# A Mamba-2 mixer with routed experts on one core: pair products behind the work beside, exponential into SBUF, streamed expert weights

## The chip, the cores and the metric

One core of a Trainium2 chip runs the whole kernel. Its engines are TensorE (PE; PEld is its weight load), VectorE (DVE), ScalarE (ACT), GpSimd (POOL) and the queue that issues transfers (SP). The metric is the device time of one execution in microseconds (us). Before: 733.5 us, the median of three runs (730.05 to 734.57).

## The reference

x has 4 sequences of 256 rows of 256. First a Mamba-2 mixer with 64 heads of 64 channels in 8 groups, a state of 128, is added to x and normed:

```
proj = x @ W_in                               # gate 4096, conv part 6144, dt 64
hbc  = silu(conv1d(proj[conv part], 4 taps) + b)        # x, B, C
Y    = (C B^T * exp(segsum(dt * A))) @ (x * dt) + D * x # as one causal product
g    = Y * silu(gate);  out = (g * rsqrt(mean(g^2 by group)) * norm_weight) @ W_out
x1   = layernorm(x + out)
```

Then experts, for each sequence b: 32 routing weights from the mean of x1, and with them

```
v   = sum over experts (routing * mask) * (x1 @ w_v^T)    # 64 channels
w_o = sum over experts routing * o_weights                # 64 x 256
out = layernorm(x1 + v @ w_o)
```

## The kernel before, in words

Tokens are the 1024 rows. The mixer goes group by group. A **group** has 4 channel tiles of x, one of B, one of C (12 **units**: a tile and half of the tokens) and 4 of gate (8 units). A unit is six products on TensorE (`unit`, L364 to L395; the line of the products is L393), since x and weights are split into a high and a low part. ScalarE takes the newest tap (`first_tap`) and the oldest into a buffer `shifted` (`oldest_tap`, four buffers), VectorE adds the two middle taps (`taps`, L809), and GpSimd adds the buffer (`add_oldest`, L1158).

A group has 4 sequences of 4 head pairs, so 16 **steps** q. In each, TensorE makes a pair's cumulative differences in the bank `lmat` (`differences`, L436 and L438), ScalarE takes the exponential in place (L720), VectorE multiplies with the scores into `mix` in SBUF (`mixing`, L838), TensorE multiplies with x * dt (`mixed`, L452 and L457), and VectorE adds D * x (`take_y`, L847). Causality is in the differences: rows of `cs_l` and `cs_s` hold a large number above the diagonal (**mask rows**), set once at the start.

The order is written out by hand. The table `BESIDE` (L53) says what else a step does for this or the next group: "u" a unit of the next group, "x0", "x1" transposes of x for the next sequence, "s" scores, "q" sums of squares, "oa", "ob" the output projection of a sequence (`project_out`, L478) in two halves. Steps 0 to 11 have x, x, s and three units in each four; steps 12 and 14 project sequences 0 and 1. In TensorE's step the differences of pair q come first, then `mixed` of pair q-1, then the work beside.

GpSimd runs for each sequence the gate multiply (`gate_y`, L1166), which waits for y of the fourth pair, and two sums of squares; in step 12 the root of sequence 0 (`root`, L1179) stands behind the gate multiply of sequence 2, and VectorE's `take_out` (L863) needs the root. The two banks `misc` are used in turn: a use waits until the one before the last has been read.

The last group has no next group and puts differences in turn into `lmat` and `proj`. Behind it come the norm, the routing (small operations on VectorE) and the **tail**: the weights of 32 experts, loaded 64 rows at a time on 128 partitions, are summed with the routes (L610), the values are made (L620), the summed w_o is transposed (L628), and eight output products (L637) are added to x1 on VectorE (L1114) and normed.

The start: GpSimd sets constants, low parts, and in `set_rows` (L1251 to L1267) the mask rows of both buffers, then its first `add_oldest`. The queue SP loads the first cumulative sums when these are stored and the rows are set.

## Time and profile before

| | |
|---|---|
| runs | 730.05, 734.57, 733.5 us |
| profiled execution | 732.6 us, span 730.8 us, mean clock 0.937 |
| PE busy | 634.7 us (87%) |
| DVE busy | 444.8 us (61%) |
| ACT busy | 395.0 us (54%) |
| POOL busy | 377.8 us (52%) |

The span runs from the first to the last instruction. A busy share is an average over the start (about 76 us), seven groups of about 76 us with a next group, the last group and the tail. What one change is worth depends on which engine has no gap in the stretch that it touches. The granted clock is a share of TensorE's full 2.4 GHz. Matmul rows count passes: a product in fp32 has two.

### The profile page before, as it was taken

What the parts mean: (1) busy time and instruction counts of PE and PEld (TensorE: products, weight loads), DVE (VectorE), ACT (ScalarE), POOL (GpSimd) and SP (SyncE); (2) the same over time, 40 slices, a digit from 0 to 9 for tenths busy, and PEclk for the clock granted to TensorE, in tenths of its full rate; (3) what the DMA queues carried; (4) which work ended last, traced back from release to release, by engine and by line L of the source; (5) the groups of instructions that cost most, each with busy time, mean ns of one, the idle gap of its engine ahead of it and who ended that gap; (6) DMA issues with size and microseconds to landing.
All of it is one profiled execution on the core that took longest, in us unless ns stands there. A gap on an engine that the chain in (4) does not pass through costs nothing.

```text
span 730.8 us, 10597 instructions
## 1 busy us (share of the span) xinstructions
PE 634.7 (87%) x3480; PEld 449.8 (62%) x3480; DVE 444.8 (61%) x764; ACT 395.0 (54%) x522; POOL 377.8 (52%) x287
## 2 busy tenths in 40 slices
PE   5357899999998899988998899899999998984795
PEld 3235456765676567855784568656765676563793
DVE  4387587358742985288626873687358743975105
ACT  6366464766565655766466746665766556521001
POOL 6974576617581666446653666275717661452001
PEclk9868799999999999999999999999999999997556
DMA  6102020003000200021000200020001046000001
GB/s 247 47 1 55 7 102 3 3 2 105 3 3 2 104 4 3 1 71 37 3 1 5 102 4 1 3 103 3 3 0 34 3 96 137 4 1 1 0 1 58
DMA packets 11973, 24.89 MB, mean 34 GB/s; under 512 B 5912, under 2 KB 9368, under 8 KB 10392
## 3 DMA queue, kind: packets, MB, share of 16 engines
q1 hardware_dynamic: 11928, 24.25, 10.9%
q8 instruction: 33, 0.54, 0.3%
q14 instruction: 12, 0.10, 0.1%
HBM read 22.21 MB, written 2.03 MB: 33 GB/s over the span
## 4 chain that ended last, share of the span: by engine, by line
PE 53%; DVE 24%; issue 9%; ACT 6%; POOL 5%; DMA 2%; DVEq 1%; SPq 1%; ACTq 0%; POOLq 0%
PE proj L393 17%; PE misc L478 15%; DVE mix_all L838 8%; DVE conv L809 6%; PE misc L610 4%; ACT lmat L720 3%; PE yps L457 3%; DVE xdt L824 3%; PE lmat L393 3%; PE yps L452 3%; PE misc L407 3%; DVE y_all L847 3%; PE lmat L436 2%; POOL y_all L1166 1%; PE misc L467 1%
## 5 line engine op out<-in xcount | busy, mean ns | idle before, releaser
L1158 POOL TENSOR_TENSOR conv<-conv,shifted 128x506 f32<-128x506 f32 x96 | 125.9, 1314 | 132.2 <-DVE conv L809 131.6
L838 DVE TENSOR_TENSOR mix_all<-lmat,score 128x768 f32<-128x768 f32 x120 | 114.5, 954 | 91.2 <-ACT lmat L720 90.8
L393 PE MATMUL proj<-x_hi,w_hi 128*128 128x512 f32 x280 | 125.2, 447 | 20.0 <-DVE conv L809 18.6
L720 ACT ACTIVATE lmat<-lmat 128x768 f32<-128x768 f32 x120 | 95.6, 797 | 69.7 <-PE lmat L438 67.3
L809 DVE SCALAR_TENSOR_TENSOR conv<-proj,taps,conv 128x510 f32<-128x510 f32 (+1 forms) x152 | 113.0, 744 | 15.5 <-ACT shifted L672 12.8
L478 PE MATMUL misc<-wo_nw,y_all 128*128 128x256 f32 x512 | 120.3, 384 | 0.0
L393 PE MATMUL proj<-x_hi,w_lo 128*128 128x512 f32 x280 | 112.7, 402 | 0.0
L393 PE MATMUL proj<-x_lo,w_hi 128*128 128x512 f32 x280 | 111.8, 399 | 0.0
L1166 POOL TENSOR_TENSOR y_all<-y_all,gate 128x1024 f32<-128x1024 f32 x32 | 75.7, 2367 | 68.3 <-DVE y_all L847 68.3
L661 ACT ACTIVATE conv<-proj,taps 128x512 f32<-128x512 f32 x76 | 59.1, 777 | 91.9 <-PE proj L393 91.6
L478 PEld LDWEIGHTS misc<-wo_nw,y_all 128*128 128x128 f32 x512 | 96.2, 191 | 20.0 <-issue 3.5
L393 PEld LDWEIGHTS proj<-x_hi,w_hi 128*128 128x128 f32 x280 | 54.0, 193 | 42.4 <-DVE conv L809 21.3
L457 PE MATMUL yps<-mix_all,xdt 128*64 128x256 f32 x512 | 77.4, 381 | 0.0
L436 PE MATMUL lmat<-cs_l,cs_s 102*128 102x512 bf16 x120 | 47.0, 391 | 33.4 <-DVE mix_all L838 26.8
L847 DVE SCALAR_TENSOR_TENSOR y_all<-conv,dnw,yps 128x256 f32<-128x256 f32 x128 | 60.4, 472 | 2.2 <-PE yps L457 2.0
L393 PEld LDWEIGHTS proj<-x_hi,w_lo 128*128 128x128 f32 x280 | 53.9, 193 | 12.7
L686 ACT ACTIVATE gate<-proj 128x512 f32<-128x512 f32 x64 | 38.0, 595 | 40.8 <-PE proj L393 40.8
L452 PE MATMUL yps<-mix_all,xdt 128*64 128x128 f32 x512 | 56.5, 299 | 3.8 <-DVE mix_all L838 3.8
L393 PEld LDWEIGHTS proj<-x_lo,w_hi 128*128 128x128 f32 x280 | 54.4, 194 | 8.2
L672 ACT ACTIVATE shifted<-proj,taps 128x506 f32<-128x506 f32 x76 | 51.0, 672 | 13.4 <-POOL conv L1158 13.4
L863 DVE SCALAR_TENSOR_TENSOR acc<-misc,rstd,acc 128x256 f32<-128x256 f32 x64 | 27.9, 477 | 47.4 <-PE misc L478 46.5
L824 DVE TENSOR_TENSOR xdt<-misc,dt_tok 128x512 f32<-128x512 f32 x64 | 43.1, 684 | 16.1 <-PE misc L407 16.0
(165 smaller groups left out, 926.5 us busy)
## 6 DMA issues: line engine op xcount, KB each, us to landing
w_raw<-w_in SPq DMA_DIRECT2D x8, 1280.0 KB, 5.6
wo_raw<-w_out SPq DMA_DIRECT2D x8, 512.0 KB, 5.8
conv<-w_v SPq DMA_DIRECT2D x4, 512.0 KB, 8.3
w_raw<-w_o SPq DMA_DIRECT2D x4, 512.0 KB, 16.2
conv<-xT SPq DMA_DIRECT2D x1, 1024.0 KB, 4.9
acc<-x_rows SPq DMA_DIRECT2D x1, 1024.0 KB, 7.3
cs_l<-cs_l_dram SPq DMA_DIRECT2D x64, 9.0 KB
cs_s<-cs_s_dram SPq DMA_DIRECT2D x64, 6.0 KB
```

What stands on the lines that cost most here:

```text
L393: mm = pe.matmul(unit_bank(n, u), lhsT=w[:, j, k, :], rhs=x[:, k, half * HALF:(half + 1) * HALF], start=(i == 0), stop=(i == len(parts) - 1))
L436: pe.matmul(banks[:, 0:2 * SEQ], lhsT=s_rows[:, p, 0, :], rhs=l_rows[:, p, 0:2, :, :].rearrange("r c i l -> r (c i l)"), start=True, stop= ...
L452: pe.matmul(yp[i * HD:(i + 1) * HD, P:SEQ], lhsT=xdt[b % 2][:, 1, ch], rhs=mix[q % 2][:, 2, i, :], start=True, stop=False, skip_group_chec ...
L457: mm = pe.matmul(yp[i * HD:(i + 1) * HD, 0:SEQ], lhsT=xdt[b % 2][:, 0, ch], rhs=mix[q % 2][:, 0:2, i, :], start=False, stop=True, skip_gro ...
L478: mm = pe.matmul(misc_bank("oa", b)[:, t * DM:(t + 1) * DM], lhsT=y[Y_BUF[b]][:, j, t * P:(t + 1) * P], rhs=wo_nw[:, j, :], start=(j == 0) ...
L720: act.activation(pair, pair, ACT.Exp, scale=-1.0).then_inc(exp_done, 1)
L809: ins = dve.scalar_tensor_tensor(out=dst[:, :, s:SEQ], in0=src[:, :, 0:SEQ - s], scalar=taps_of[k][:, j, TAPS - 1 - s:TAPS - s], in1=dst[: ...
L824: dve.tensor_tensor(xdt[b % 2][:, c, :].rearrange("p (h c) -> p h c", h=HG), src, dts, ALU.mult).then_inc(misc_free, 1)
L838: dve.tensor_tensor(mix[q % 2][:, :, :, :], pair_banks(q, last).rearrange("p (c i l) -> p c i l", c=3, i=2), score[b % 2][:, :].rearrange( ...
L847: ins = dve.scalar_tensor_tensor(out=y[Y_BUF[b]][:, p, :], in0=conv_tile(k, p)[:, b * SEQ:(b + 1) * SEQ], scalar=dnw[k][:, 0, p:p + 1], in ...
L1158: pool.tensor_tensor(dst, dst, src, ALU.add).then_inc(conv_done, 1)
L1166: pool.tensor_tensor(y[Y_BUF[b]][:, :, :], y[Y_BUF[b]][:, :, :], gv, ALU.mult).then_inc(gated, 1)
```

## The change

- **Order.** `mixed` of pair q-1 stands behind the work beside in TensorE's step, and of the last pair behind the first unit that follows. VectorE's step is mixing, the work beside, taps, and y last. `differences` waits for the exponential two banks back and no longer for the mixing.
- **Exponential.** ScalarE writes it to `mix` in SBUF, and the mixing multiply works there in place. ScalarE waits in addition until TensorE has read the buffer.
- **Mask rows.** VectorE clears `cs_l` (as words) and copies the mask in, GpSimd sets ones and the select. GpSimd's set-up starts with the mask; its first scaling of w_out stands behind the first additions.
- **Tail.** The routes, 32 columns padded with zeros, are the weights that stand, and the expert weights stream in 16 products of 512 columns into four column groups. The sums are copied, w_v is transposed by eight, w_o is selected with columns of the identity into rows by 16 products of 256, and values and outputs contract over 128 rows, of which half are padding.

```diff
-            sp.wait_ge(rows_set, ROWS_SET)
+            sp.wait_ge(rows_set, 2 * 3)
+            sp.wait_ge(mask_rows, 2 * 2)
...
                 if last:
                     if q == 1:
                         pe.wait_ge(gate_done, GATE_U * GROUPS)
-                    pe.wait_ge(mix_done, QS * g + q)
-                else:
-                    pe.wait_ge(mix_done, QS * g + q + 1)
+                    pe.wait_ge(exp_done, QS * g + q - 1)
+                elif q >= 1 or not isinstance(g, int) or g >= 1:
+                    pe.wait_ge(exp_done, QS * g + q)
...
                             differences(g, q)
                         elif q + 1 < QS:
                             differences(g, q + 1, True)
-                        mixed(g, q - 1)
                     elif not project:
                         differences(g, 1, True)
                     for what, i in BESIDE[q]:
@@ -520,14 +523,16 @@
                             sum_squares(g, i)
                         else:
                             project_out(g, i, ("oa", "ob").index(what))
+                    if q >= 1:
+                        mixed(g, q - 1)
...
-                mixed(g, QS - 1)
                 if not project:
+                    mixed(g, QS - 1)
...
                 units(2 * SPLIT_T, 1)
+                mixed(g, QS - 1)
                 project_out(g, BATCH - 2, 0)
...
-            for w, src, dst in ((0, wv_sb, misc[0]), (1, wo_sb, misc[1])):
+            for w, src, banks in ((0, wv_sb, misc), (1, wo_sb, [lmat[:, 0, :], lmat[:, 1, :]])):
+                for m in range(EHQ // 2):
+                    j = 32 * (m % 4)
+                    mm = pe.matmul(banks[m // 4][j:j + 32, :], lhsT=route[:, w, :, :].rearrange("p q b -> p (q b)"),
+                                   rhs=src[:, 2 * m:2 * m + 2, :].rearrange("p h c -> p (h c)"), start=True, stop=True)
+                mm.then_inc(tail_pe, 1)
+
+            pe.wait_ge(tail_a, 1)
+            pe.wait_ge(tail_v, V_ROUTE + 3)
+            for k in range(KT):
+                for a in range(2):
+                    for x in range(2):
+                        mm = pe.transpose(proj[:, k, (2 * a + x) * P:(2 * a + x + 1) * P],
+                                          packed[0][:, a, x * DM + k * P:x * DM + (k + 1) * P], ident[:, :])
+            mm.then_inc(wv_turned, 1)
+            pe.wait_ge(tail_a, 2)
+            pe.wait_ge(tail_v, V_ROUTE + 4)
+            for b in range(BATCH):
+                for a in range(2):
+                    for x in range(2):
+                        n = 32 * (2 * a + x)
+                        mm = pe.matmul(misc[b // 2][n:n + 32, (b % 2) * DM:(b % 2 + 1) * DM],
+                                       lhsT=ident[:, b:P:BATCH], rhs=packed[1][:, a, x * DM:(x + 1) * DM],
+                                       start=True, stop=True)
+                if b % 2 == 1:
+                    mm.then_inc(wo_turned, 1)
+            pe.wait_ge(tail_a, 3)
+            pe.wait_ge(tail_v, V_ROUTE + 5)
+            for b in range(BATCH):
                 for k in range(KT):
-                    for h in range(EHQ):
-                        c0 = (k * EHQ + h) * QUART * BATCH
-                        mm = pe.matmul(dst[:, c0:c0 + QUART * BATCH], lhsT=src[:, h, k * P:(k + 1) * P],
-                                       rhs=route[:, w, :, :], start=True, stop=True)
-                mm.then_inc(tail_pe, 1)
-
-            for b in range(BATCH):
-                if b == 0:
-                    pe.wait_ge(tail_a, 1)
-                if b >= 2:
-                    pe.wait_ge(tail_a, 1 + b - 1)
-                for k in range(KT):
-                    mm = pe.matmul(proj[0:EH, b % 2, 0:SEQ], lhsT=wvT[:, k, :, b],
+                    mm = pe.matmul((lmat, proj)[b // 2][:, b % 2, 0:SEQ], lhsT=wvT[:, k, :, b],
                                    rhs=x1T[:, k, b * SEQ:(b + 1) * SEQ], start=(k == 0), stop=(k == KT - 1))
                 mm.then_inc(tail_pe, 1)
-                if b == 1:
-
-                    pe.wait_ge(tail_v, V_ROUTE + 3)
-                    for bb in range(BATCH):
-                        for k in range(KT):
-                            mm = pe.transpose(lmat[0:EH, bb // 2, (bb % 2) * DM + k * P:(bb % 2) * DM + (k + 1) * P],
-                                              woT[:, k, :, bb], ident[:, :])
-                    mm.then_inc(wo_turned, 1)
...
                     act.wait_ge(l_ready, QS * g + q + 1)
+                    act.wait_ge(y_ready, QS * g + q + 1)
                     pair = pair_banks(q, not project)
-                    act.activation(pair, pair, ACT.Exp, scale=-1.0).then_inc(exp_done, 1)
+                    act.activation(mix_all[:, q % 2, :], pair, ACT.Exp, scale=-1.0).then_inc(exp_done, 1)
...
             act.wait_ge(tail_pe, 3)
-            act.activation(wvT[:, :, :, :].rearrange("p k h b -> p (k h b)"), misc[0][:, :], ACT.Copy) \
-                .then_inc(tail_a, 1)
+            act.activation(packed[0][:, 0, :], misc[0][:, :], ACT.Copy).then_inc(tail_a, 1)
+            act.wait_ge(tail_pe, 4)
+            act.activation(packed[1][:, 1, :], lmat[:, 1, :], ACT.Copy).then_inc(tail_a, 1)
+            act.wait_ge(wv_turned, 1)
+            act.activation(wvT[:, 0, :, :].rearrange("p n b -> p (n b)"), proj[:, 0, :], ACT.Copy).then_inc(tail_a, 1)
...
-            def mixing(g, q, last):
+            def mixing(g, q):
 
                 b = q // PAIRS
                 if q % PAIRS == 0:
                     dve.wait_ge(misc_free, misc_no(g, "s", b) + 3)
                 dve.wait_ge(exp_done, QS * g + q + 1)
                 dve.tensor_tensor(
-                    mix[q % 2][:, :, :, :], pair_banks(q, last).rearrange("p (c i l) -> p c i l", c=3, i=2),
+                    mix[q % 2][:, :, :, :], mix[q % 2][:, :, :, :],
                     score[b % 2][:, :].rearrange("p (c l) -> p c l", c=3).unsqueeze(2).to_broadcast([P, 3, 2, P]),
                     ALU.mult).then_inc(mix_done, 1)
 
...
-                dve.wait_ge(y_ready, QS * g + q + 1)
+                dve.wait_ge(y_ready, QS * g + q + 3)
...
-                    mixing(g, q, not project)
+                    mixing(g, q)
                     if q >= 1:
-                        if ("ob", 0) in BESIDE[q - 1]:
-                            take(q - 1)
-                            take_y(g, k, q - 1)
-                        else:
-                            take_y(g, k, q - 1)
-                            take(q - 1)
+                        take(q - 1)
                         all_taps(q - 1)
+                        take_y(g, k, q - 1)
                     if q == 14 and not project:
                         x1_stats(0)
+                take(QS - 1)
                 take_y(g, k, QS - 1)
-                all_taps(QS - 1)
-                take(QS - 1)
...
+            dve.memset(var[1][:, :], 0.0).then_inc(y_ready, 2)
 
             chain(dve.memset(carry[:, :], 1.0))
             chain(dve.memset(carry.rearrange("h (t l) -> h t l", l=P)[:, :, 0:1], 0.0))
-            for k in range(2):
-                dve.memset(cs_s[k][:, :, :, :], 1.0).then_inc(rows_set, 1)
-
+            def clear_rows(k):
+
+                dve.memset(cs_l[k][:, :, :, :, :].rearrange("r p c i l -> r (p c i l)").bitcast(F32), 0.0) \
+                    .then_inc(rows_zero, 1)
+                dve.memset(cs_s[k][:, :, :, :], 1.0).then_inc(s_ones, 1)
+                dve.wait_ge(rows_zero, k + 1)
+                dve.wait_ge(mask_step, 3)
+                for c in (0, 2):
+                    dve.tensor_copy(cs_l[k][0:MASK_ROWS, :, c, :, :],
+                                    two_of[:, :].unsqueeze(1).unsqueeze(1).to_broadcast([MASK_ROWS, PAIRS, 2, P])) \
+                        .then_inc(mask_rows, 1)
+
+            clear_rows(0)
             dve.wait_ge(x_hi_done, 1)
             dve.tensor_tensor(x_lo[:, 0, :], x_raw[:, 0, :], x_hi[:, 0, :].bitcast(F32), ALU.subtract) \
                 .then_inc(x_lo_done, 1)
+            clear_rows(1)
             dve.wait_ge(w_hi_done, 1)
...
+            dve.wait_ge(tail_pe, 3)
+            tail(dve.tensor_copy(packed[0][:, 1, :], misc[1][:, :]), wait=False)
             dve.wait_ge(tail_pe, 4)
-            tail(dve.tensor_copy(woT[:, :, :, :].rearrange("p k h b -> p (k h b)"), misc[1][:, :]), wait=False)
-            dve.wait_ge(wo_turned, 1)
-            tail(dve.tensor_copy(wo_b[:, :, :].rearrange("h (a b) d -> h a (b d)", a=2), lmat[0:EH, :, :]), wait=False)
-            assert tv[0] == V_ROUTE + 4
+            tail(dve.tensor_copy(packed[1][:, 0, :], lmat[:, 0, :]), wait=False)
+            dve.wait_ge(wv_turned, 1)
+            tail(dve.tensor_copy(wvT[:, 1, :, :].rearrange("p n b -> p (n b)"), proj[:, 1, :]), wait=False)
+            for a in range(2):
+                dve.wait_ge(wo_turned, a + 1)
+                tail(dve.tensor_copy(wo_b[:, 2 * a:2 * a + 2, :].rearrange("p b d -> p (b d)"), misc[a][:, :]), wait=False)
...
+            def set_ones(k):
+
+                pool.wait_ge(rows_zero, k + 1)
                 for i, r in enumerate(HEAD_ROW):
-                    pool.wait_ge(rows_set, done + 1 + i)
                     pool.memset(cs_l[k][r:r + 2 * NPART, :, :, i, :], 1.0).then_inc(rows_set, 1)
-                pool.wait_ge(mask_step, 3)
-                for i, c in enumerate((0, 2)):
-                    pool.wait_ge(rows_set, done + 3 + i)
-                    pool.tensor_copy(cs_l[k][0:MASK_ROWS, :, c, :, :],
-                                     two_of[:, :].unsqueeze(1).unsqueeze(1).to_broadcast([MASK_ROWS, PAIRS, 2, P])) \
-                        .then_inc(rows_set, 1)
...
+                pool.wait_ge(s_ones, k + 1)
+                below = cs_s[k][0:MASK_ROWS, :, :, :].rearrange("r p c s -> r (p c) s")
+                pool.affine_select(out=below, in_=below, compare_op=ALU.is_ge, fill=0.0,
                                    base=-2, pattern=[[0, 2 * PAIRS], [1, P]], channel_multiplier=-2).then_inc(rows_set, 1)
-
+                pool.wait_ge(rows_set, 3 * k + 3)
+
+            set_ones(0)
             pool.wait_ge(x_hi_done, KT)
             pool.tensor_tensor(x_lo[:, 1, :], x_raw[:, 1, :], x_hi[:, 1, :].bitcast(F32), ALU.subtract) \
                 .then_inc(x_lo_done, 1)
             pool.wait_ge(w_lo_done, 1)
             split_lo(0, 1)
-            scale_out_weights(0, 0, 0)
-            set_rows(0)
-            set_rows(1)
-            pool.wait_ge(rows_set, ROWS_SET)
+            pool.wait_ge(w_lo_done, 2)
+            set_ones(1)
+            pool.wait_ge(rows_set, 2 * 3)
```

TensorE in a group, from the differences of pair 12 to the products of pair 11 (mix_all is `mix`, yps the bank of a pair, L478 the output projection). Before:

```order
L436 MATMUL lmat<-cs_l,cs_s 128x512 [waits mix_done]
L438 MATMUL lmat<-cs_l,cs_s 128x256
L452 MATMUL yps<-mix_all,xdt 64x128 [waits y_free,mix_done]
L452 MATMUL yps<-mix_all,xdt 64x128
L457 MATMUL yps<-mix_all,xdt 64x256 x2
L399 REGISTER_ALU
L478 MATMUL misc<-wo_nw,y_all 128x256 [waits wo_scaled,misc_free]
L478 MATMUL misc<-wo_nw,y_all 128x256 x7
```

and now:

```order
L440 MATMUL lmat<-cs_l,cs_s 128x512 [waits exp_done,cs_loaded1]
L442 MATMUL lmat<-cs_l,cs_s 128x256
L403 REGISTER_ALU
L482 MATMUL misc<-wo_nw,y_all 128x256 [waits wo_scaled,misc_free]
L482 MATMUL misc<-wo_nw,y_all 128x256 x7
L449 REGISTER_ALU
L456 MATMUL yps<-mix_all,xdt 64x128 [waits y_free,mix_done]
L456 MATMUL yps<-mix_all,xdt 64x128
L461 MATMUL yps<-mix_all,xdt 64x256 x2
```

The projection stood behind the products of pair 11 and stands ahead of them, and the differences wait for exp_done where they waited for mix_done.

VectorE, one step with x and taps, from a mixing multiply to the next (conv<-proj are taps, y_all is y, xdt is x * dt). Before:

```order
L838 TENSOR_TENSOR mix_all<-lmat,score 128x768 [waits exp_done]
L847 SCALAR_TENSOR_TENSOR y_all<-conv,dnw,yps 128x256 [waits y_ready]
L824 ISA [waits misc_ready]
L824 TENSOR_TENSOR xdt<-misc,dt_tok 128x512
L805 REGISTER_ALU
L809 SCALAR_TENSOR_TENSOR conv<-proj,taps,conv 128x2x255 [waits old_tap]
L809 SCALAR_TENSOR_TENSOR conv<-proj,taps,conv 128x2x254 [waits tap_step]
```

and now:

```order
L858 TENSOR_TENSOR mix_all<-mix_all,score 128x768 [waits exp_done]
L844 ISA [waits misc_ready]
L844 TENSOR_TENSOR xdt<-misc,dt_tok 128x512
L825 REGISTER_ALU
L829 SCALAR_TENSOR_TENSOR conv<-proj,taps,conv 128x2x255 [waits old_tap]
L829 SCALAR_TENSOR_TENSOR conv<-proj,taps,conv 128x2x254 [waits tap_step]
L866 REGISTER_ALU
L867 SCALAR_TENSOR_TENSOR y_all<-conv,dnw,yps 128x256 [waits y_ready]
```

y moved from behind the mixing multiply to the step's end; the multiply's input is mix_all and no longer the bank lmat.

TensorE in the tail, from the routed sums to the values (conv and w_raw hold the expert weights, ident is the identity). Before:

```order
L610 MATMUL misc<-route,conv 128x16 [waits experts_loaded,tail_v]
L610 MATMUL misc<-route,conv 128x16 x31
L610 MATMUL misc<-route,w_raw 128x16 x32
L620 MATMUL proj<-conv 64x256 [waits tail_a]
L620 MATMUL proj<-conv 64x256 x3
L628 MATMUL lmat<-ident,conv 64x128 [waits tail_v]
L628 MATMUL lmat<-ident,conv 64x128 x7
L620 MATMUL proj<-conv 64x256 [waits tail_a]
L620 MATMUL proj<-conv 64x256
```

and now:

```order
L615 MATMUL misc<-conv,route 32x512 [waits experts_loaded,tail_v]
L615 MATMUL misc<-conv,route 32x512 x7
L615 MATMUL lmat<-w_raw,route 32x512 x8
L624 MATMUL proj<-ident,conv 128x128 [waits tail_v,tail_a]
L624 MATMUL proj<-ident,conv 128x128 x7
L633 MATMUL misc<-conv,ident 32x256 [waits tail_v,tail_a]
L633 MATMUL misc<-conv,ident 32x256 x15
L642 MATMUL lmat<-conv 128x256 [waits tail_v,tail_a]
L642 MATMUL lmat<-conv 128x256 x3
L642 MATMUL proj<-conv 128x256 x4
```

64 narrow products became 16 wide ones, and the transposes of w_o became those of w_v with 16 selecting products behind them.

## Rows read from the trace of the kernel before

**Rows 1.** Busy us by stretch: PE, PEld, DVE, ACT, POOL; then granted clock, DMA share.
```profile
155.60:191.96 36.36, 32.46 (x206) 19.48 (x206) 31.55 (x49) 23.91 (x33) 21.57 (x15) 1.00 0.16 54
...
682.00:709.20 27.20, 27.20 (x129) 27.16 (x129) 0.00 (x0) 0.60 (x1) 0.00 (x0) 0.50 0.00 1
```

**Rows 2.** Waits, 156.6 to 187 and a whole group: us, times, longest.
```profile
DVE mix_all L838 <- ACT lmat L720: 3.9, 5, 1.4
...
PE yps L452 <- DVE mix_all L838: 0.5, 1, 0.5
```

**Rows 3.** Order of time, start: from, us, engine, line, operation, count, idle before.
```profile
2.61 0.91 DVE L968 MEMSET cs_s<- 102x1024 bf16 x1 [0.28 <-DVE y_all L966]
...
17.43 2.66 POOL L1255 MEMSET cs_l<- 102x3072 bf16 x1
...
35.85 0.53 POOL L1279 MEMSET sq_half<- 128x512 f32 x1
...
37.63 0.68 ACT L672 ACTIVATE shifted<-proj,taps 128x506 f32<-128x506 f32 x1 [13.44 <-POOL conv L1158]
...
38.35 1.53 DVE L809 SCALAR_TENSOR_TENSOR conv<-proj,taps,conv 128x510 f32<-128x510 f32 x2 [11.43 <-ACT shifted L672]
...
49.80 0.41 DVE L1015 TENSOR_SCALAR mix_all<-y_all 64x1024 bf16<-64x1024 bf16 x1
```

**Rows 4.** Order of time: two VectorE operations with two SBUF inputs, and GpSimd.
```profile
39.80 2.37 DVE L1002 TENSOR_TENSOR_SCAN conv<-y_all,conv 64x1024 f32<-64x1024 f32 x1
...
39.97 3.26 POOL L1158 TENSOR_TENSOR conv<-conv,shifted 128x506 f32<-128x506 f32 x1
...
43.51 1.49 DVE L1004 TENSOR_TENSOR conv<-conv 64x512 f32<-64x512 f32 x1
...
44.41 1.72 POOL L1158 TENSOR_TENSOR conv<-conv,shifted 128x506 f32<-128x506 f32 x1
```

**Rows 5.** Order of time: one VectorE step of the group, and GpSimd beside it.
```profile
161.44 0.96 DVE L838 TENSOR_TENSOR mix_all<-lmat,score 128x768 f32<-128x768 f32 x1
161.45 1.26 POOL L1158 TENSOR_TENSOR conv<-conv,shifted 128x506 f32<-128x506 f32 x1 [11.49 <-DVE conv L809]
...
162.31 0.47 DVE L847 SCALAR_TENSOR_TENSOR y_all<-conv,dnw,yps 128x256 f32<-128x256 f32 x1
...
162.70 0.68 DVE L824 TENSOR_TENSOR xdt<-misc,dt_tok 128x512 f32<-128x512 f32 x1
...
163.30 1.52 DVE L809 SCALAR_TENSOR_TENSOR conv<-proj,taps,conv 128x510 f32<-128x510 f32 x2
...
164.74 0.95 DVE L838 TENSOR_TENSOR mix_all<-lmat,score 128x768 f32<-128x768 f32 x1
...
166.13 2.93 POOL L1139 TENSOR_TENSOR w_lo<-w_raw,w_hi 128x1280 fp32r<-128x1280 f32 x1
```

**Rows 6.** Order of time, steps 12 to 14: projection, gate multiply, root, update, projection.
```profile
191.82 3.72 PE L478 MATMUL misc<-wo_nw,y_all 128*128 128x256 f32 x16
...
193.46 2.35 POOL L1166 TENSOR_TENSOR y_all<-y_all,gate 128x1024 f32<-128x1024 f32 x1 [2.44 <-DVE y_all L847]
195.78 0.70 POOL L1179 TENSOR_TENSOR rstd<-var,mhalf 128x2 f32<-128x2 f32 x1
...
197.61 0.87 DVE L863 SCALAR_TENSOR_TENSOR acc<-misc,rstd,acc 128x256 f32<-128x256 f32 x2
...
199.67 3.72 PE L478 MATMUL misc<-wo_nw,y_all 128*128 128x256 f32 x16
```

**Rows 7.** First products, a pair's products, the routed sums, the first residual add.
```profile
6.66 5.34 PE L561 MATMUL misc<-conv,wdt 128*64 128x512 f32 x8 [6.66 <-DMA sig<-gates]
...
157.32 0.60 PE L457 MATMUL yps<-mix_all,xdt 128*64 128x256 f32 x4
...
681.76 27.49 PE misc L610 x128
...
716.67 0.43 DVE L1114 TENSOR_TENSOR gate<-yps,acc 128x256 f32<-128x256 f32 x1 [1.34 <-PE yps L637]
```

75 lines of the change are left out of this document (39 added, 36 removed).

## The prediction

> **What bounds the kernel now.** I read the busy time by stretches first, then who waited for whom, then the order of single instructions. In the first twelve steps of a group TensorE is busy 32.5 of 36.4 us and VectorE 31.6, at full clock [rows 1]: neither has room, and both wait in the gaps of the other. TensorE's idle 3.9 us there and 0.5 us at the last pair are waits for the mixing multiply; VectorE waits for the exponential 3.9 us in five waits ahead of the eleventh pair [rows 2]. The stretch 682 to 709 holds nothing but TensorE's routed products, at granted clock 0.50 [rows 1]. At the start GpSimd sets up mask rows from 17.43 to 35.77 us, its first addition of taps comes at about 36.4, and ScalarE has stood 13.44 us and VectorE 11.43 us behind it [rows 3].
>
> The profiled execution took 732.6 us (span 730.8 and 1.8 around it), the median of the three runs is 733.5, the lowest 730.05. The sum is made on 732.6; 0.9 lies inside the spread of the runs. A measurement of this kernel can tell about 1% from no change.
>
> **Start: -12 us.** GpSimd loses both clears of cs_l, both pairs of copies and both of its waits for them. Left are, for each buffer, two memsets and a select. VectorE gets, for each buffer, a clear of 1536 words, a memset of ones that it had before, and two copies of 64x1024. A memset of 1024 elements takes 0.91 us [rows 3], so the clear costs 1.4, if it goes by elements, and a copy lies between 0.41, a bf16 operation of that size [rows 3], and 0.91; I take 0.7, that is 2.8 us more for each buffer. The first buffer is done about when x arrives. The second stands ahead of the first w_lo and makes it, and TensorE's first product, up to 1.7 us later. ScalarE doesn't read a product before its tables and softplus are through, so that this is covered. GpSimd is through at about 22 us instead of 36.4, when VectorE has the first taps ready. From 38.35 us on VectorE works without a gap through the taps and cumulative sums, and the stores and loads of these follow; the 11.43 us come off whole. A part of the backlog goes too: VectorE's 1.49 us for an addition of 512 columns [rows 4] holds a wait of 0.9 behind GpSimd, which the backlog caused. Together 12, between 10 and 13. The scaling of w_out, moved to GpSimd's end of the start, has its first reader 80 us later: nothing.
>
> **The eight groups, ports.** The exponential now goes to SBUF and the mixing multiply reads both inputs there. In the kernel before, every VectorE operation inside a group reads at most one operand from SBUF. At the start there are three with two. The scan starts at 39.80 and GpSimd's addition, begun at 39.97, takes 3.26 us instead of 1.26: it has stood until the scan ended at 42.17. The next row is the other way: the addition of cs sums asks at 43.51, runs only behind GpSimd's addition, and the following one on GpSimd takes 1.72 [rows 4]. So the two take turns, each for a whole instruction, and VectorE gets in between two of GpSimd's. The Trainium skill (SBUF — State Buffer, Who interferes with whom) has it as a rule: two SBUF inputs on VectorE contend with a GpSimd instruction that reads SBUF, and one blocks until the other is through. By that rule the sum is the one below; if nothing blocked, it would be that of the first rival.
>
> VectorE's step is now: mixing 0.87, x 0.60, taps 1.44, y 0.39, by the distances of starts in [rows 5], 3.30 in all. GpSimd's addition (1.26) starts when the taps end; the mixing asks 0.39 later and waits 0.87. Followed through the first ten steps: 0.9 and 0.9 behind additions, 2.0 behind w_lo (2.93 long, [rows 5]), then in the next four between 0.7 and 2.5 (whether the mixing comes just before or just after the end of the gate multiply of 2.35, [rows 6]), and 0 to 1.2 for the eleventh. That is 4.5 to 7.5 us; I take 6.0. Against it: of the 3.9 us that VectorE waits there for the exponential about 3.3 go, since a pair's differences wait no longer for the mixing but for the exponential of the pair before. TensorE at step 12 needs the mixing of pair 10 and no longer that of pair 11: a step of 3.3 less the 0.8 of a pair's products, 2.5 earlier. The 0.5 us at the last pair go.
>
> **The eight groups, a new wait.** In step 12 the two output projections (3.7 us, [rows 6]) now stand ahead of the products of pair 11. So y of pair 11, the gate multiply of sequence 2 (2.35), the root queued behind it on GpSimd (0.70) and the output update of sequence 0 on VectorE (0.87) all start about 3.6 us later. The second projection (199.67) needs the bank that this update frees. Counted from step 12: 0.4 + 3.6 + 0.8 + 0.5 for y, then 2.35 + 0.7 + 0.9 makes 9.4; TensorE is there at 8.3. It stands 1.1 us, and up to 2.0 if the mixing of pair 13 gets in between gate and root; I take 1.6. Queued behind the update are VectorE's y and mixing, with no one waiting.
>
> Sum for a group: 6.0 - 3.3 - 2.5 - 0.5 + 1.6 = +1.3, between -1.1 and +3.2. Seven groups: **+9**, between -8 and +22.
>
> **Last group: +5.** Its steps have no products of a next group, VectorE sets them, and GpSimd has a gate multiply and two sums in each four steps: about 1 us more for each of three rounds. The new wait is longer here, since TensorE has less to do in step 13 (there at 6.9 instead of 8.3): 2.5 us. Between 0 and 9.
>
> **Tail: -19.** 128 weight loads and products of 16 columns take 27.49 us, and it is 34.9 us from 681.76 to the first residual add at 716.67 [rows 7]. Now the routes stand still (32 columns wide) and the expert weights stream: 16 products of 512 columns, then 8 transposes, 16 products of 256, 8 of 256. A pass of 512 columns takes 0.86 us at half clock (two passes a product; the eight passes of the first products took 5.34 us, half of them at either clock); a pass of 256 takes 0.22 at full clock (3.72 for 16, [rows 6]). In the mixed products four passes of 256 for two column halves end in 0.60 us [rows 7] where one after the other they would need 1.05: different column groups run side by side. With four groups side by side the 16 products cost 3.4 us (full) to 6.9 (half), the selection of w_o 1.7 to 3.4, the transposes (16 passes of 128) 1.8 to 3.5, the values 3.4 to 6.9; a copy of 0.7 lies open before the selection, the others beside the other half of the weights. The narrow products kept the clock at half. At the start the clock came to full within the first products of 512 columns, after 3.4 us, so I take half for the first 4 us and full behind them: 5.6 + 1.8 + 0.7 + 1.7 + 3.4 + 2.5 for semaphores, copies and the first output product = 15.7, 19.2 less than 34.9. Half throughout gives 24 (-11), column groups in turn at full clock behind the first 4 us 31 (-4).
> From there VectorE's adds set the pace as before.
> The skill's TensorEngine Tiling (Array Packing), Theoretical Speedup, gives up to four times for a small dimension of at most 32. By that page the first stage is the 3.4 to 6.9 above; the trace shows two side by side only.
>
> **The sum:** 732.6 - 12 + 9 + 5 - 19 = 715.6, so **716 us**. Its own range is 700 to 731.
>
> **Rivals.**
> 1. *The port does not bite* (the mixing is small and GpSimd half idle). For: GpSimd is busy 52% of the span only. Against: the two rows above. The waits fall away; the groups then gain TensorE's 4.3 us less the 1.1 of the new wait, seven times 22, and the last group costs 2.5: 732.6 - 12 - 22 + 2.5 - 19 = 682. Chance 0.08.
> 2. *Column groups take turns.* The tail gives 4 instead of 19: 731; at half clock it costs 55 us, and the kernel 755. Chance 0.10, mostly the first.
> 3. *The port becomes the bound, slower than before.* Port time in four steps is GpSimd's 8.2 us (three additions, gate, two sums) and 3.5 of mixing, 11.7 in a cycle of 12.4. If each mixing waits for most of an instruction, because GpSimd's backlog never empties, ten waits grow from 6.0 to 12 us: 42 more for seven groups, 5 for the last, 763. It is slower than before from an average of 0.85 us a mixing (I expect 0.6). For: the load of 94%. Against: the small steps give GpSimd a chance to catch up. Chance 0.10.
> 4. *The change does not reach the start*, because set-up by VectorE delays x_lo and w_lo by more than the cover: 12 us less gain, 728. It is inside the range; 0.04.
> My forecast keeps 0.68.
>
> **Chances.** Faster by over 1% means below 726. Nine tenths of my case lie there (0.61), rival 1 whole and a third of rival 2: 0.72. Within 1% lie the rest of my case, most of rival 2, and rival 4: 0.17. Slower is rival 3 and the half-clock end of rival 2: 0.11. The range takes in most of my case and rivals 2 and 4, not 1 and 3: 694 to 732.
>
> **What would show it.** Start: the first GpSimd addition near 22 us and cs loads 11 to 12 us earlier. Port: mean time of the mixing multiply (0.95 before) near 1.5 us, and of GpSimd's additions above 1.31. If it stays at 0.95, rival 1 holds. New wait: TensorE idle 1 to 2 us ahead of the second projection of each group. Tail: 15 us or so between route and first residual add, with clock 1.0 behind the first stage. I am wrong if GpSimd's gate multiplies run late enough to hold ScalarE's squares, or if TensorE waits for pair products in short steps.

## The result, and the profile after

The changed kernel takes 756.3 us, median of four runs (754.7 to 756.7), against 731.8 for the kernel before beside it (729.6 to 734.6): a ratio of 1.033, interval 1.028 to 1.038. The forecast was 716, between 694 and 732. The profiled execution took 756.7 us (span 754.9), so 24.1 us more than the 732.6 of the profile before.

The groups of the page of after that answer to [rows 1, 2, 5] (busy, mean ns of one, idle before and its releaser):
```profile
L858 DVE TENSOR_TENSOR mix_all<-mix_all,score 128x768 f32<-128x768 f32 x128 | 185.4, 1449 | 51.0 <-ACT mix_all L736 50.0
L1190 POOL TENSOR_TENSOR conv<-conv,shifted 128x506 f32<-128x506 f32 x96 | 131.1, 1374 | 106.0 <-DVE conv L829 105.7
L397 PE MATMUL proj<-x_hi,w_hi 128*128 128x512 f32 x280 | 126.5, 452 | 43.7 <-DVE conv L829 41.4
L482 PE MATMUL misc<-wo_nw,y_all 128*128 128x256 f32 x512 | 130.0, 406 | 26.9 <-DVE acc L883 17.6
```
The mixing multiply has gone from 954 to 1449 ns, VectorE as a whole from 444.8 to 513.9 us. TensorE's waits now name the taps (41.4 us, 18.6 before) and the output update (17.6).

I take the time apart by the starts of the mixing multiplies, 16 to a group. The first comes at 65.41 us instead of 77.39. The numbers below are distances of starts: means over the seven groups that have a next one, and the last group, which has none. "Route" is the first routed product.

| us | before | after | forecast of the difference |
|---|---|---|---|
| to the first mixing | 77.39 | 65.41 | -12 |
| 1st to 13th, mean | 37.44 | 40.26 (+2.8) | +2.7 |
| 13th to next 1st, mean | 39.69 | 43.35 (+3.7) | -1.4 |
| seven groups | 539.9 | 585.3 (+45.4) | +9 |
| last group, 1st to 13th | 21.97 | 23.81 (+1.8) | } +5 |
| last group, 13th to 16th | 9.47 | 20.25 (+10.8) | } |
| 16th to route | 33.0 | 32.5 (-0.5) | 0 |
| route to first residual add | 34.9 | 13.7 (-21.2) | -19 |

**First twelve steps.** The sixth of the seven groups, by stretches (columns as in [rows 1]); the first stretch ends at the 13th mixing, the second at the next group. The third is the last group from 674.50, near its 13th mixing, to its 16th, the fourth the tail from the route on:
```profile
486.64:526.31 39.67, 32.67 (x198) 20.12 (x198) 37.30 (x48) 24.50 (x33) 23.84 (x15) 0.96 0.14 49
526.31:568.23 41.92, 39.87 (x213) 31.16 (x213) 19.80 (x34) 23.03 (x29) 22.94 (x17) 1.00 0.01 2
674.50:694.80 20.30, 16.65 (x76) 11.79 (x75) 8.05 (x17) 3.49 (x4) 6.39 (x5) 0.75 0.00 0
727.26:740.95 13.69, 13.69 (x92) 7.91 (x92) 3.49 (x6) 3.33 (x7) 0.00 (x0) 0.81 0.00 0
```
In the first, VectorE is busy 37.3 of 39.7 us where it was 31.6 of 36.4 [rows 1]; the wait for the port is inside its instructions. TensorE waits there for the taps, 5.0 us in three waits, the longest 3.3. In the order of time that longest one is
```profile
495.49 1.28 POOL L1190 TENSOR_TENSOR conv<-conv,shifted 128x506 f32<-128x506 f32 x1 [2.94 <-DVE conv L829]
...
495.71 1.87 DVE L858 TENSOR_TENSOR mix_all<-mix_all,score 128x768 f32<-128x768 f32 x1
496.73 3.62 POOL L1171 TENSOR_TENSOR w_lo<-w_raw,w_hi 128x1280 fp32r<-128x1280 f32 x1
...
498.36 2.80 DVE L858 TENSOR_TENSOR mix_all<-mix_all,score 128x768 f32<-128x768 f32 x1
...
501.08 1.52 DVE L829 SCALAR_TENSOR_TENSOR conv<-proj,taps,conv 128x510 f32<-128x510 f32 x2
...
502.65 0.50 PE L397 MATMUL proj<-x_hi,w_hi 128*128 128x512 f32 x1 [3.27 <-DVE conv L829]
```
The fourth mixing asks 0.2 us after an addition of taps has begun, and stands 0.9 us. The w_lo subtraction has first stood behind a mixing (until 497.6), then the fifth mixing stands behind w_lo until 500.35, and TensorE's unit waits for the taps behind that.

**Steps 12 to 14**, what answers to [rows 6]:
```profile
526.06 3.72 PE L482 MATMUL misc<-wo_nw,y_all 128*128 128x256 f32 x16 [1.25 <-DVE score L849]
...
531.27 2.38 POOL L1198 TENSOR_TENSOR y_all<-y_all,gate 128x1024 f32<-128x1024 f32 x1 [3.93 <-DVE y_all L867]
...
531.89 2.57 DVE L858 TENSOR_TENSOR mix_all<-mix_all,score 128x768 f32<-128x768 f32 x1 [0.78 <-ACT mix_all L736]
...
533.61 1.42 POOL L1211 TENSOR_TENSOR rstd<-var,mhalf 128x2 f32<-128x2 f32 x1
...
535.06 0.88 DVE L883 SCALAR_TENSOR_TENSOR acc<-misc,rstd,acc 128x256 f32<-128x256 f32 x2 [0.60 <-POOL rstd L1211]
...
535.99 3.29 PE L482 MATMUL misc<-wo_nw,y_all 128*128 128x256 f32 x14 [2.04 <-DVE acc L883]
```
Before, the gate multiply began 1.6 us after the first projection's start [rows 6]; now 5.2. The second projection waits 2.04 us for the update, and the first one had already waited 1.25 us, for the score. In the last group the same chain is worse:
```profile
674.26 5.41 PE L482 MATMUL misc<-wo_nw,y_all 128*128 128x256 f32 x16 [0.47 <-DVE score L849]
...
681.07 2.36 POOL L1198 TENSOR_TENSOR y_all<-y_all,gate 128x1024 f32<-128x1024 f32 x1 [6.75 <-DVE y_all L867]
...
681.42 2.83 DVE L858 TENSOR_TENSOR mix_all<-mix_all,score 128x768 f32<-128x768 f32 x1 [0.42 <-ACT mix_all L736]
...
683.39 1.42 POOL L1211 TENSOR_TENSOR rstd<-var,mhalf 128x2 f32<-128x2 f32 x1
...
685.83 6.54 PE L482 MATMUL misc<-wo_nw,y_all 128*128 128x256 f32 x16 [3.36 <-DVE acc L883]
```
TensorE idles 3.4 us, and both projections, 3.72 us at full clock, take 5.4 and 6.5: the record has 0.50 in parts of both (mean 0.75 in the third stretch above).

**Tail**, what answers to [rows 7]:
```profile
727.26 3.64 PE L615 MATMUL misc<-conv,route 128*32 128x512 f32 x16 [0.42 <-DVE route L1124]
...
730.67 2.82 PE L615 MATMUL lmat<-w_raw,route 128*32 128x512 f32 x16
...
733.42 1.09 PE L624 MATMUL proj<-ident,conv 128*128 128x128 f32 x8
...
734.45 1.96 PE L633 MATMUL misc<-conv,ident 128*32 128x256 f32 x32
...
740.92 0.42 DVE L1146 TENSOR_TENSOR gate<-yps,acc 128x256 f32<-128x256 f32 x1 [3.75 <-PE yps L652]
```
The 27.49 us of routed products are 6.2 now, at 0.50 until 732.5 and full clock behind.

### The profile page after: what moved, and what is told of

The parts are those of the page before. It is cut to its first block, busy times and chain, and to the rows that moved or that the text cites. A ratio compares the mean times of both kernels' runs of the same rounds, so it can differ in the third digit from the quotient of the medians.

```text
span 754.9 us, 10666 instructions
## 1 busy us (share of the span) xinstructions
PE 629.7 (83%) x3416; PEld 438.5 (58%) x3416; DVE 513.9 (68%) x774; ACT 398.2 (53%) x524; POOL 401.4 (53%) x282
## 4 chain that ended last, share of the span: by engine, by line
PE 48%; DVE 31%; issue 11%; ACT 4%; POOL 3%; DMA 1%; DVEq 1%; SPq 1%; POOLq 0%; ACTq 0%
PE misc L482 16%; PE proj L397 15%; DVE mix_all L858 11%; DVE conv L829 8%; PE yps L461 3%; DVE xdt L844 3%; PE lmat L397 3%; DVE y_all L867 3%; ACT mix_all L736 2%; PE yps L456 2%; DVE score L849 2%; POOL rstd L1211 2%; PE misc L411 1%; PE lmat L440 1%; POOL y_all L1198 1%
## 5 line engine op out<-in xcount | busy, mean ns | idle before, releaser
L858 DVE TENSOR_TENSOR mix_all<-mix_all,score 128x768 f32<-128x768 f32 x128 | 185.4, 1449 | 51.0 <-ACT mix_all L736 50.0
L1190 POOL TENSOR_TENSOR conv<-conv,shifted 128x506 f32<-128x506 f32 x96 | 131.1, 1374 | 106.0 <-DVE conv L829 105.7
L736 ACT ACTIVATE mix_all<-lmat 128x768 f32<-128x768 f32 x120 | 97.4, 811 | 129.2 <-PE lmat L442 121.0
L397 PE MATMUL proj<-x_hi,w_hi 128*128 128x512 f32 x280 | 126.5, 452 | 43.7 <-DVE conv L829 41.4
L1198 POOL TENSOR_TENSOR y_all<-y_all,gate 128x1024 f32<-128x1024 f32 x32 | 85.2, 2664 | 136.7 <-DVE y_all L867 136.7
L482 PE MATMUL misc<-wo_nw,y_all 128*128 128x256 f32 x512 | 130.0, 406 | 26.9 <-DVE acc L883 17.6
L482 PEld LDWEIGHTS misc<-wo_nw,y_all 128*128 128x128 f32 x512 | 101.9, 203 | 51.5 <-DVE acc L883 21.1
L397 PE MATMUL proj<-x_hi,w_lo 128*128 128x512 f32 x280 | 114.4, 409 | 0.0
L397 PE MATMUL proj<-x_lo,w_hi 128*128 128x512 f32 x280 | 113.9, 407 | 0.0
L867 DVE SCALAR_TENSOR_TENSOR y_all<-conv,dnw,yps 128x256 f32<-128x256 f32 x128 | 60.5, 473 | 41.3 <-PE yps L461 41.3
L461 PE MATMUL yps<-mix_all,xdt 128*64 128x256 f32 x512 | 80.2, 393 | 0.0
L701 ACT ACTIVATE gate<-proj 128x512 f32<-128x512 f32 x64 | 38.2, 596 | 40.0 <-PE proj L397 39.9
L1171 POOL TENSOR_TENSOR w_lo<-w_raw,w_hi 128x1280 fp32r<-128x1280 f32 x15 | 48.8, 3256 | 7.4 <-ACT w_hi L665 4.9
```

The costliest lines, as they stand in the source:

```text
L397: mm = pe.matmul(unit_bank(n, u), lhsT=w[:, j, k, :], rhs=x[:, k, half * HALF:(half + 1) * HALF], start=(i == 0), stop=(i == len(parts) - 1))
L461: mm = pe.matmul(yp[i * HD:(i + 1) * HD, 0:SEQ], lhsT=xdt[b % 2][:, 0, ch], rhs=mix[q % 2][:, 0:2, i, :], start=False, stop=True, skip_gro ...
L482: mm = pe.matmul(misc_bank("oa", b)[:, t * DM:(t + 1) * DM], lhsT=y[Y_BUF[b]][:, j, t * P:(t + 1) * P], rhs=wo_nw[:, j, :], start=(j == 0) ...
L736: act.activation(mix_all[:, q % 2, :], pair, ACT.Exp, scale=-1.0).then_inc(exp_done, 1)
L858: dve.tensor_tensor(mix[q % 2][:, :, :, :], mix[q % 2][:, :, :, :], score[b % 2][:, :].rearrange("p (c l) -> p c l", c=3).unsqueeze(2).to_ ...
L867: ins = dve.scalar_tensor_tensor(out=y[Y_BUF[b]][:, p, :], in0=conv_tile(k, p)[:, b * SEQ:(b + 1) * SEQ], scalar=dnw[k][:, 0, p:p + 1], in ...
```

## The experiments

Two theories stood at first. A: the port is what costs, since VectorE's multiply waits behind GpSimd. B: the order is what costs, since y and all that hangs on it come late. C is on the clock, D and E are on the halves of the order.

All times are medians; ratios are to the kernel before on the same chip (731.9 us), with the interval. The numbers of stretches in the text are again distances of mixing starts.

**The parts outside the groups.** `start` has the hunks of the set-up alone, `start_tail` those and the tail:
```
 start:      + clear_rows(k) on VectorE, set_ones(k) on GpSimd, two_of first
 start_tail: + matmul(banks[j:j + 32, :], lhsT=route[:, w], rhs=src[:, 2 * m:2 * m + 2, :])
```


> The kernel before with the new start alone (mask rows by GpSimd and VectorE, w_out scaled at the end of the start). In the profiled runs the first mixing multiply came 12.0 us earlier (77.39 before, 65.41 after) and nothing behind the start hangs on it. Both theories say: about 12 us less than before, 720 us, with the tail and the groups as they were. If the loss sat in the start (clock, later w_out scaling), it would be 730 or more.

Measured 718.8 us (0.981, 0.979 to 0.984): 13 less.

> The kernel before with the new start and the streamed expert weights; exponential in PSUM and the order of the pair products as before. From route to first residual add the changed kernel took 13.7 us where before took 34.9. Both theories: 732 - 12 - 21 = 699 us. Everything that the full change lost must then lie in the exponential and the order: 756 - 699 = 57 us. If the tail's gain depended on the new order, it would be 710 or more.

Measured 697.4 us (0.954, 0.951 to 0.958): another 21 less. Both gains are there without the rest and add up, and this kernel beats both. So the exponential and the order cost 756 - 697 = 59 us.

**Exponential against order.** The full change with the pair products and y where they were:
```
     differences(g, q)
+    mixed(g, q - 1)            # TensorE: ahead of the work beside
...
+    take_y(g, k, q - 1)        # VectorE: ahead of take and taps
     take(q - 1); all_taps(q - 1)
```


> The full change with the order of before: a pair's products ahead of the work beside, y ahead of the taps; the exponential still goes to SBUF. Theory A (the port is what costs: VectorE's mixing with two SBUF inputs stands behind GpSimd, 0.5 us on the mean and 1.85 us behind the w_lo subtraction, which makes TensorE wait and drops its clock): most of the 57 us stays, 735 to 760. Theory B (the order is what costs: y, gate multiply, root and output update come late and hold the second projection; the port's 0.5 us are mostly hidden): 699 to 712. Mean mixing multiply about 1.4 us in both.

Measured 713.0 us (0.974, 0.972 to 0.976): 16 of the 59 are the exponential's, 43 the order's. That is 1 above theory B's range and far below theory A's. The waits of TensorE between first and thirteenth mixing (us, times, longest), here and in `after`:
```profile
PE yps L457 <- DVE mix_all L857: 5.2, 7, 1.5
```
```profile
PE proj L397 <- DVE conv L829: 5.0, 3, 3.3
PE misc L482 <- DVE score L849: 1.2, 1, 1.2
PE yps L456 <- DVE mix_all L858: 0.7, 2, 0.5
```
The new order did take away TensorE's wait for the mixing. It came back as a wait for taps and score, which stand behind the same mixing on VectorE, and was longer.

**The port by itself.** `start_tail`, with one operand changed, so that the mixing multiply has two SBUF inputs and leaves out the exponential's values:
```
-   mix[q % 2], pair_banks(q, last), score broadcast
+   mix[q % 2], score broadcast,     score broadcast
```


> The kernel with the new start and tail (697.4 us) with one input changed: the mixing multiply takes the score tile twice, both inputs from SBUF, and leaves out the exponential's values; every wait and every order stays. The exponential is still computed in PSUM. What it costs is the port alone. Theory A (the port by itself is what the SBUF exponential costs): 713 or more, up to 725, since the SBUF exponential as a whole cost 15.6 and also lets the differences start earlier. Theory B (the port is hidden by slack; the 15.6 us come from the exponential's new wait for the products of two pairs before): 697 to 703. Mean mixing multiply 1.2 to 1.3 us.

Measured 733.6 us (1.002, 1.000 to 1.004): 36 us for the port, more than theory A's top. So the port costs 36, and all that `exp_sbuf` has besides gives 20 back (713.0 - 733.6); most of that are the differences that wait for an exponential only, 3.4 us a group in the first twelve steps (40.90 to 37.53). The median mixing of `port_only` takes 959 ns (957 before): the second SBUF input costs nothing but where it stands behind GpSimd. Of the port's 36, the first twelve steps take 4.0 us a group (36.92 to 40.90) and the end of a group 1.0 (39.67 to 40.63). Its fifth mixing stands behind the whole w_lo subtraction:
```profile
485.29 2.92 POOL L1174 TENSOR_TENSOR w_lo<-w_raw,w_hi 128x1280 fp32r<-128x1280 f32 x1
```
```profile
485.62 3.40 DVE L856 TENSOR_TENSOR mix_all<-score 128x768 f32<-128x768 f32 x1 [0.56 <-ACT lmat L734]
```

**The turns of the loop.** The six groups ahead of the last two are written as a loop of two groups that runs three times, so it jumps back behind the second and the fourth. There the first mixing of the next group comes late in `exp_sbuf`; first its rows, then those of `start_tail`:
```profile
221.83 1.28 ACT L735 ACT_TABLE_LOAD   x1 [2.35 <-issue]
...
223.92 0.81 ACT L735 ACTIVATE mix_all<-lmat 128x768 f32<-128x768 f32 x1 [0.81 <-issue]
...
224.77 0.96 DVE L857 TENSOR_TENSOR mix_all<-mix_all,score 128x768 f32<-128x768 f32 x1 [4.67 <-ACT mix_all L735]
```
```profile
215.91 1.28 ACT L734 ACT_TABLE_LOAD   x1
...
217.21 0.80 ACT L734 ACTIVATE lmat<-lmat 128x768 f32<-128x768 f32 x1
...
218.03 0.96 DVE L856 TENSOR_TENSOR mix_all<-lmat,score 128x768 f32<-128x768 f32 x1 [1.52 <-ACT lmat L734]
```
ScalarE stands 2.35 and 0.81 us for nothing that the profile shows. The ends of the second and fourth group take 43.4 and 43.1 us, where the first, third, fifth and sixth take 40.3: about 6 us in the whole. All ten kernels that write the exponential to SBUF have these two stops, and none of the other four, `port_only` among them. The instruction queue q14 on their pages has 23 or 24 packets, where it has 12 on the other four. Whether it is ScalarE's additional wait in each step or the new target that brings the stops was not tested.

**The order, by places.** From step 12 on the old order again, in all groups:
```
+   if q >= 12: mixed(g, q - 1)      # ahead of BESIDE[q]; y ahead of the taps
```


> The full change, but from the thirteenth pair's step on a pair's products stand ahead of the work beside again (and y ahead of the taps), as in the kernel before; the first twelve steps stay as changed. In the two traces the end of a group (thirteenth mixing to the next group's first) takes 43.4 us on the mean after and 39.7 before, and in the last group thirteenth to last mixing 20.3 against 9.5. Theory B (order): these 7 x 3.7 + 10.8 = 36 us come back, 720. Theory A (port): the stalls at the end of a group are of the port and stay, 745 to 757. The 3.5 us a group between the fifth and ninth mixing stay in either.

Measured 730.6 us (0.998, 0.996 to 0.999): 26 of the 43 come back, 36 were expected. The 13th-to-next distance falls from 43.35 to 41.32 and not to the 39.69 of before, which `exp_sbuf` (41.29) doesn't reach either; the last group's 13th to 16th falls from 20.3 to 11.2.

The other 17.6 us lie in the first twelve steps. They have two halves, VectorE's and TensorE's, each put into `exp_sbuf` alone:
```
 y_last:   take(q - 1); all_taps(q - 1); take_y(g, k, q - 1)    # for q < 12
 pe_late:  BESIDE[q] ...; mixed(g, q - 1)                       # for q < 12
```


> The kernel with SBUF exponential and the old order (713.0 us), with one thing of the new order in the first twelve steps: VectorE takes y behind the taps instead of ahead of them; TensorE's order stays. Theory D (who gets the port: with y between the taps and the next mixing multiply, GpSimd's addition, released by the taps, starts first and the mixing stands 0.9 us behind it): most of the 17.6 us between this kernel (713.0) and the one that has the new order in the first twelve steps (730.6) appears here, 725 to 731, and the mixing's mean rises from 1.25 to about 1.4 us. Theory E (TensorE's late pair products cost it): 711 to 716.

Measured 722.8 us (0.987, 0.984 to 0.991): 10 of the 17.6, between the ranges of the two theories. Theory D has the direction, and a little over half of the size. The page's two rows show the trade; first `exp_sbuf`, then `y_last`:
```profile
L857 DVE TENSOR_TENSOR mix_all<-mix_all,score 128x768 f32<-128x768 f32 x128 | 159.3, 1245 | 67.9 <-ACT mix_all L735 67.0
L1194 POOL TENSOR_TENSOR conv<-conv,shifted 128x506 f32<-128x506 f32 x96 | 149.1, 1556 | 118.9 <-DVE conv L828 118.1
```
```profile
L857 DVE TENSOR_TENSOR mix_all<-mix_all,score 128x768 f32<-128x768 f32 x128 | 176.7, 1381 | 60.6 <-ACT mix_all L735 60.5
L1198 POOL TENSOR_TENSOR conv<-conv,shifted 128x506 f32<-128x506 f32 x96 | 138.5, 1449 | 104.5 <-DVE conv L828 103.6
```
With the taps directly ahead of it, the mixing has the port before the addition that these taps release, and GpSimd, which has time, waits (1556 ns). With y between, GpSimd begins first and VectorE, which has none, waits (1381 instead of 1245). The Trainium skill (SBUF — State Buffer, Who interferes with whom) says that issue order decides who blocks; the two pairs of rows agree.

> The same kernel (713.0 us), with the other half: TensorE does a pair's products behind the work beside in the first twelve steps, VectorE still takes y ahead of the taps, so that y waits for the later products and the taps with it. Theory D: the port is as before, but y's wait is new; 713 to 725. Theory E: 725 or more. I have no strong expectation between them; 722.

Measured 724.6 us (0.990, 0.986 to 0.993): 12. The port is not what this half costs: the mixing's mean is 1201 ns, below the 1245 of `exp_sbuf`. In the sixth group VectorE waits 3.8 us, in three waits, for the later products ahead of y, and TensorE behind it 3.0 us for the taps and 2.3 for x; `exp_sbuf` has none of the three waits there. Both halves together are 17.6, less than their sum of 21.5.

> The kernel with the new order in the first twelve steps (730.6 us), with y taken one step later, right behind the next mixing multiply, so that the mixing again follows the taps without anything between. Theory D: the mixing gets the port ahead of the addition, its mean falls from 1.42 to 1.2 to 1.3 us and 10 to 17 us come back: 714 to 721. Theory E, or if the later gate multiplies cost as much: 728 to 735.

```
+   if 2 <= q <= 12: take_y(g, k, q - 2)     # right behind mixing(g, q)
```
Measured 727.2 us (0.995, 0.991 to 0.999; ten runs between 723.8 and 734.1), 3 less than 730.6, at the edge of what can be told. The mixing's mean fell to 1309 ns and the first twelve steps to 38.4 us, from 39.8; the end of a group and the last group lost most of it (42.4 from 41.3, and 37.2 from 35.0). As a remedy it misses; that the position of y moves the port's waits, it shows.

**The w_lo subtraction.** In `after`, cut to a fifth, and cut in two:
```
 no_wlo:      + hi = lo + 1                     # 128x256 of 128x1280
 wlo_halves:  + tensor_tensor(w_lo[lo:mid] ...); tensor_tensor(w_lo[mid:hi] ...)
```


> The full change with GpSimd's second subtraction of a group (w_lo, 128x1280, 3.3 us on the mean) cut to 128x256; the low part of those weights is left out of the products from the second group on. Theory: the mixing of the fifth pair stands 1.85 us behind this subtraction, TensorE idles 3.3 us for the taps behind it and then runs 3.4 us at half clock, together 3.5 us a group between the fifth and the ninth mixing: 756 - 25 = 731. Rival: these 3.5 us come from the order of taps and y in every step, and w_lo is only where they show: 748 to 756.

> The full change with the same subtraction of w_lo in two instructions of 128x768 and 128x512 instead of one. If a whole instruction holds the port, the mixing of the fifth pair gets in between: it waits at most about 1.0 us instead of 1.85, TensorE's gap shrinks to about 2.4 us, and 7 x 1 to 7 x 3.5 us come back: 732 to 749. If the port is taken turns on in smaller pieces, or the order is what costs, nothing changes: 754 to 758.

Measured 758.6 us (1.036, 1.034 to 1.039) and 754.4 us (1.034, 1.027 to 1.041). Neither brings what was forecast. At their place both did what they should: the fifth mixing takes 0.95 and 1.17 us instead of 2.80, and the fifth to ninth, 16 us in `after`, takes 12.0 in `no_wlo`. Of these 4.0, 2.7 are lost again in the next four steps, the second line:
```profile
500.37:512.36 11.99, 10.56 (x70) 6.87 (x70) 11.75 (x19) 7.65 (x11) 8.97 (x6) 1.00 0.43 157
512.36:527.37 15.01, 10.89 (x63) 6.52 (x60) 13.69 (x18) 7.92 (x11) 9.84 (x7) 0.88 0.01 2
```
A later mixing stands 0.9 us behind an addition, TensorE idles 2.0 us for the taps and 2.1 for the score, and its granted clock is 0.88 on the mean. The rest goes at the ends of the groups, which take 45.1 us on the mean instead of 43.4 (44.5 in `wlo_halves`); why they do is open. So one blocker was not the cause. VectorE is busy 11.75 of 11.99 us in the one stretch and 13.69 of 15.01 in the other: as long as it has no slack, the next wait behind GpSimd stops TensorE. (The pieces were 128x512 first and 128x768 second.)

**The clock.** Products without a use fill TensorE's gaps, in all groups at two places, and then only in the last group:
```
 keep_busy:  + 12 x matmul(yps[(q - 1) % 2][:, 0:SEQ], ident, causal)   # step 5
             +  8 x the same                                            # ahead of project_out(g, 1, 0)
 busy_last:  + 12 x the same, last group only
```


> The full change with 12 products of 256 columns (2.8 us, into a free PSUM bank, results not used) ahead of the fifth unit, where TensorE idles 3.3 us, and 8 (1.9 us) ahead of the second output projection, where it idles 2.0 us. No wait is shortened. Theory C (a third to a half of the loss is the clock: about 14 stretches of 3.4 us at half clock in the groups, each after such a gap, each costing up to 1.7 us): the half-clock stretches go, 735 to 742. Rival (the engines behind would have waited anyway, the clock is a symptom): 753 to 760.

Measured 756.5 us (1.036, 1.033 to 1.039), as `after`. The mean clock rose from 0.94 to 0.974, and the time did not move. I had mis-sized the filling: eight products are 16 passes and take 3.62 us, not 1.9. In the first twelve steps the filling is about 2 us longer than the gap, and they take 39.9 us against 39.7: neither its length nor the full clock is seen there, where VectorE is busy 37.2 of 39.9 us. From the 13th mixing on it costs (44.2 from 43.4 on the mean), and in the last group it gains: 13th to 16th 15.8 us instead of 20.3.

> The full change (756.3 us) with 12 products of 256 columns, results not used, ahead of the second output projection of the last group alone, where TensorE idles 3.4 us and the projection then takes 6.54 us, the better part of it at half clock. Theory C (the clock is a cost of its own there): the projection takes about 3.7 us again and 2 to 4.5 us come back: 752 to 754. Rival (the clock is only a symptom): 756 to 758.

Measured 752.9 us (1.028, 1.024 to 1.032), with an interval that overlaps that of `after`. The trace is clearer:
```profile
686.44 5.35 PE L509 MATMUL yps<-causal,ident 128*128 128x256 f32 x24
691.63 3.62 PE L483 MATMUL misc<-wo_nw,y_all 128*128 128x256 f32 x16
```
From the begin of the gap to the end of the projection it is 8.8 us instead of 9.9, though the filling is 1.8 longer than the gap. So the half clock in the last group is a cost of its own, of 2.9 us in this projection, but in the twelve steps it hides behind VectorE. The gain of 1.1 us that the rows show is less than the 3.4 between the medians, and the trace is of the slowest of the four runs: its seven groups, where the code is that of `after`, take 589.0 us instead of 585.3.

## Why the prediction was wrong, point by point

- **Start, -12:** right, 12.0 in the trace and 13 in `start`. The first GpSimd addition comes at 22.64 us (forecast 22).
- **Port and relief in the first twelve steps, 6.0 - 3.3 us a group:** the sum is near, +2.8 against +2.7, and that is luck, since the parts are not all right. The mixings of the group at 486.64 take 6.0 us more than twelve of 954 ns, and the mean of all is 1.45 us (forecast 1.5). But the experiments split it otherwise: the port alone is 4.0 (`port_only` against `start_tail`, 40.90 - 36.92), the relief -3.4 (`exp_sbuf`, 37.53), and the order +2.7 (`after`, 40.26), at which I had put nothing. A port term 2.0 too high and an order term of 2.7 left out nearly cancel. I looked at who holds the port, and not at who gets it first when y stands between taps and mixing.
- **The relief at step 12, -2.5 us a group: this step failed.** "TensorE at step 12 needs the mixing of pair 10 and no longer that of pair 11" is true of the pair products only. The projection needs a bank that the score frees, and VectorE takes the score behind that same mixing 11: the row `1.25 <-DVE score L849`. The projection starts 0.25 us ahead of the 13th mixing; before, it was 0.14, so that of the 2.5 about 0.1 came. The other relief, TensorE's wait of 0.5 us at the last pair, did go in the sixth group.
- **The new wait, +1.6 us a group:** right in place and near in size, 2.04 (I gave 1.1 to 2.0). Not in the sum: half clock in the second projection of some groups (5.41 and 5.37 us instead of 3.72 in the first two).
- **Two costs at the end of a group that the sum had at nothing:** the port, 1.0 us a group by `port_only` (40.63 - 39.67), since port waits were counted up to the eleventh pair only; and ScalarE's stops at the two turns of the loop, about 6 us in all.
- The forecast missed by 41 us in the profiled execution. The ends of the seven groups are 35 of them: -1.4 us a group forecast, +3.7 measured. The last group is 8, the first twelve steps 1, and the tail gave 2 back.
- **Last group, +5:** measured 12.6. The wait was 3.4 instead of 2.5, and the half clock behind it, which has nothing to hide it there, was not in my sum: 1.7 and 2.8 us in the two projections. The mixing of pair 13 got in between gate and root and held the root 0.7 us.
- **Tail, -19:** 13.7 us against my 15.7, by the mechanism named. The clock came back after 5.3 us rather than 4. Four column groups did run side by side: 16 passes of 256 columns take 3.72 us at full clock [rows 6], so that 32 of 512 columns one after the other would take 14.9 even at full clock (an estimate); they took 6.2, of which 5.3 were at half clock. That bears out the up to four times of the Trainium skill (TensorEngine Tiling (Array Packing), Theoretical Speedup).
- **Rivals:** 1, 2 and 4 fell. Rival 3, the port as the bound, had the right sign and nearly the time (763), but not the mechanism: spread over its ten mixings the wait was 0.6 us, as expected, and under the 0.85 that it needed. The case that came true was not among them: port waits as forecast, which use up VectorE's slack, so that TensorE's new order gains nothing and loses at each late y.

What stays open: why ScalarE stops at the turns of the loop in the kernels with the SBUF exponential; why the ends of the groups grow in `no_wlo`; and how much of `after`'s 26 us at the group ends is clock. The fillings could not tell that, since they were too long. The granted clock bounds it: over the ends of the first, second and fourth group it is 0.96, 0.93 and 0.97, and over the other four 1.00, which is at most 6 us (an estimate from these shares). The third, fifth and sixth, at full clock and without a turn, still take 2.3 us more than before (41.8 against 39.5).

## What to carry to other kernels

A wait that an edit takes away must be followed to the next thing that the waiting instruction needs: if that is made by the same engine behind the same instruction, nothing is gained. When two engines share a port, let the one without slack ask right behind the operation that releases the other; a short operation between the two hands the port over. And count waits on an engine by its slack: once VectorE is busy 94% of a stretch, removing one blocker mostly lets the next one stop TensorE.
